# Grouped attention's output product, norm, routing and gated experts in one step, each factor of the experts on both row halves

**Trace summary.** One profiled execution on the slowest core, in us unless ns is written; L12 is line 12 of the kernel. 1 busy time (PEld: TensorE's weight loads), 2 busy tenths in 40 slices (PEclk: granted clock), 3 DMA queues, 4 the chain that ended last, 5 costly groups with the idle time before them and its releaser, 6 DMA issues. The chain is left out here.

```text
span 8342.5 us, 111322 instructions
## 1 busy us (share of the span) xinstructions
PE 6443.1 (77%) x37957; PEld 3325.0 (40%) x37957; DVE 4865.8 (58%) x11504; ACT 3507.5 (42%) x8218; POOL 1128.0 (14%) x1625
## 2 busy tenths in 40 slices
PE   4797876968778687778768787697876969678786
PEld 1243443434434344334434443343443434434443
DVE  2485654856457554676447664385645756467654
ACT  1254522735236352454425453364432735246342
POOL 0011101110022101111011110111101210111101
PEclk9888876978779787788878887798877978689787
DMA  2120013001030001200012001200013001020001
GB/s 51 39 49 1 16 34 69 17 2 30 20 70 17 16 22 33 58 9 16 21 37 56 7 16 35 62 24 1 16 35 69 17 12 25 24 64 12 16 21 36
DMA packets 239827, 245.21 MB, mean 29 GB/s; under 512 B 75228, under 2 KB 184096, under 8 KB 239040
## 3 DMA queue, kind: packets, MB, share of 16 engines
q1 hardware_dynamic: 229984, 221.70, 11.6%
q10 hardware_dynamic: 9216, 15.77, 0.7%
HBM read 158.74 MB, written 77.24 MB: 28 GB/s over the span
## 5 line engine op out<-in xcount | busy, mean ns | idle before, releaser
L832 DVE TENSOR_REDUCE partmax<-PS 114x1 f32<-114x342 f32 x5760 | 2620.2, 505 | 707.9 <-PE PS L706 559.1
L795 ACT ACTIVATE P<-PS 114x342 f32<-114x342 f32 x4192 | 1627.1, 460 | 1291.7 <-PE PS L726 882.7
L706 PE MATMUL PS<-k_pair,q_pair 96*114 96x342 bf16 (+1 forms) x1584 | 621.5, 439 | 357.8 <-PEq L52 219.8
L742 PE MATMUL PS<-P,vv 114*32 114x342 f32 x8384 | 825.1, 469 | 0.0
L795 ACT ACTIVATE gates<-PS 114x342 f32<-114x342 f32 x1424 | 553.3, 461 | 204.8 <-PE PS L726 174.5
L706 PE MATMUL PS<-FB 96*114 96x342 bf16 (+1 forms) x1584 | 540.9, 358 | 12.7 <-DVE partmax L832 11.8
L706 PEld LDWEIGHTS PS<-k_pair,q_pair 96*114 96x114 bf16 (+1 forms) x1584 | 248.9, 158 | 706.4 <-DVE partmax L832 328.1
L726 PE MATMUL PS<-q_pair,k_pair 99*114 99x342 bf16 (+1 forms) x1584 | 502.0, 327 | 0.0
L706 PE MATMUL PS<-tmp 96*114 96x342 bf16 (+1 forms) x1296 | 481.7, 409 | 18.2 <-DVE partmax L832 14.9
L1538 PE MATMUL PS<-ident,xn 114*64 114x114 f32 x432 | 92.1, 397 | 501.8 <-DVE xn L1525 501.8
L726 PE MATMUL PS<-FB 99*114 99x342 bf16 (+1 forms) x1584 | 461.6, 323 | 8.1 <-ACT P L795 4.1
(11 more groups left out here) (474 smaller groups left out, 11120.9 us busy)
## 6 DMA issues: line engine op xcount, KB each, us to landing
P<-scr_w SPq DMA_DIRECT2D x384, 171.0 KB, 3.3
scr_qa<-parts SPq DMA_DIRECT2D x16, 384.8 KB, 5.9
scr_ka<-P SPq DMA_DIRECT2D x16, 384.8 KB, 7.0
scr_qa<-parts SPq DMA_DIRECT2D x24, 256.5 KB, 8.9
scr_ka<-P SPq DMA_DIRECT2D x24, 256.5 KB, 8.4
q_pair<-scr_qa SPq DMA_DIRECT2D x32, 192.4 KB, 3.8
tmp<-scr_qa SPq DMA_DIRECT2D x32, 192.4 KB, 5.2
scr_qa<-parts SPq DMA_DIRECT2D x8, 769.5 KB, 9.8
```

The source lines that it names most:

```text
L706: last = nc.tensor.matmul(o[:, 0:CW], q[0:rows_a, t // 3, PT * (t % 3):PT * (t % 3) + PT], chunk(k[0:rows_a], kc), start=True, stop=not (m ...
L742: last = nc.tensor.matmul(accumulator(s, u), vv[:, j, 32 * v:32 * v + 32], ring(m, u), start=(j == 0), stop=(j == n_keys(stages[s][1]) - 1))
L795: nc.scalar.activation(ring(m, u), PS[0:PT, n % 3, 0:CW], ACT.Exp).then_inc(raised, 1)
L832: nc.vector.tensor_reduce(part[:, s % 2, row_of(u), t % 3, kc:kc + 1], PS[0:PT, 3 + n % 3, 0:CW], AX.X, ALU.max).then_inc(taken, 1)
```

**Old kernel.**

| | before |
|---|---|
| median of 3 runs | 8354.54 us |
| profiled execution, time | 8343.99 us |
| its span | 8342.5 us |
| TensorE busy | 6443.1 us (77%) |
| VectorE busy | 4865.8 us (58%) |
| ScalarE busy | 3507.5 us (42%) |
| GpSimd busy | 1128.0 us (14%) |
| mean granted TensorE clock | 0.822 of full speed |

**Reference program.**

```python
x = x + y @ wo.T                                    # y: the attention's output
flat = _rmsnorm(x, ln2_w).reshape(-1, Cx)
probs = jax.nn.softmax(flat @ router_w.T, axis=-1)
tp, ti = jax.lax.top_k(probs, TOPK)                 # TOPK = 2 of NE = 8
tp = tp / (jnp.sum(tp, axis=-1, keepdims=True) + 1e-09)
weights = jnp.sum(tp[..., None] * jax.nn.one_hot(ti, NE, dtype=flat.dtype), axis=1)
out = jnp.zeros_like(flat)
for e in range(NE):
    hh = jax.nn.silu(flat @ w1[e].T) * (flat @ w3[e].T)
    out = out + weights[:, e:e + 1] * (hh @ w2[e].T)
return x + out.reshape(Bx, Tx, Cx)
```

**Patch.** The eight steps become one, `grouped_tail`, in which semaphores alone order the engines. Turning, output product, norm and router logits go by chunk. The weights of the experts are laid out anew: rows 0 to 63 hold both factors' weights of the first 85 hidden features, rows 64 to 127 those of the second 85. The two halves of the first factor run side by side (`first`), and so do those of the second (`second`). `first` runs 8 units ahead of `second`; six of the first eight units stand before the transpose of the routing weights in TensorE's program. Its results stay in a ring of 10 tiles. GpSimd's product with the share covers 128 partitions, and a share's slot (5 instead of 6) is free once GpSimd has used it. `rank_top2` holds the same ranking as `route_top2` without a step of its own, and `raise_variance` the same power on GpSimd.

```diff
-            loads += [(gated_in[0:64, :, :], A["L3_ffn_w1T"].rearrange("e p n -> p e n")), (gated_in[64:128, :, :], A["L3_ffn_w3T"].rearrange("e p n -> p e n"))]
+            loads += [(gated_in[64 * g:64 * g + 64, :, 85 * part:85 * part + 85], A[name].rearrange("e p n -> p e n")[:, :, 85 * g:85 * g + 85])
+                      for g in range(2) for part, name in enumerate(("L3_ffn_w1T", "L3_ffn_w3T"))]
...
-            to_features([sq], 64, [xT[0:64, :]], pad=False)
-            token_products(64, lambda t: [(tile(x64, t), W["fo"][:, :])],
-                           lambda t0, t1, tiles: nc.vector.tensor_tensor(xn[:, t0:t1, :], xn[:, t0:t1, :], tiles, ALU.add))
-            with step("added") as (block, added):
+            grouped_tail()
+
...
+            count, F, SHARES, RING, AHEAD = 8, 85, 5, 10, 8
...
+            x_rms = gates[:, :, 0:64]
...
+            pairs = [("first", n) for n in range(AHEAD)]
+            for n in range(NU):
+                pairs += [("second", n)] + ([("first", n + AHEAD)] if n + AHEAD < NU else [])
+
+            def bank(kind, n, j):
+                return PS[0:F, 2 * (pairs.index((kind, n)) % 3) + j, 0:CW]
...
+            def shared_x(n):
+                return FB[:, 0, CW * (n % 3):CW * (n % 3) + CW]
+
+            def hid(n, j):
+                return ring[n % RING][0:F, CW * j:CW * j + CW]
...
+                    sp.wait_ge(copied, 1)
+                    sp.dma_start(shares.rearrange("e (t n) -> (e t) n", n=PT), wd_rows[0:count * NT, :]).then_inc(stored, 16)
+                    sp.wait_ge(stored, 16)
+                    for n, (c, e) in enumerate(units):
+                        if n >= SHARES:
+                            sp.wait_ge(scaled, n - SHARES + 1)
+                        sp.dma_start(share(n), scr_w[e:e + 1, CW * c:CW * c + CW].to_broadcast([128, CW])).then_inc(share_in[n % SHARES], 16)
...
+                    def first(n):
+                        c, e = units[n]
+                        free_bank("first", n)
+                        pe.wait_ge(x_high, c + 1)
+                        for j in range(2):
+                            rows = slice(64 * j, 64 * j + 64)
+                            last = nc.tensor.matmul(bank("first", n, j), gated_in[rows, e, 0:F], chunk(x2[rows], c), start=True, stop=True)
+                        last.then_inc(first_ready, 1)
+
+                    def second(n):
+                        c, e = units[n]
+                        free_bank("second", n)
+                        pe.wait_ge(scaled, n + 1)
+                        for j in range(2):
+                            rows = slice(64 * j, 64 * j + 64)
+                            last = nc.tensor.matmul(bank("second", n, j), gated_in[rows, e, F:2 * F], shared_x(n)[rows], start=True, stop=True)
+                        last.then_inc(second_ready, 1)
+
+                    def put_out(n):
+                        c, e = units[n]
+                        pe.wait_ge(weighted, 2 * n + 2)
+                        if e == 0 and c >= 2:
+                            pe.wait_ge(added, c - 1)
+                        for j in range(2):
+                            last = nc.tensor.matmul(PS[64 * j:64 * j + D, 6 + c % 2, 0:CW], gated_out[0:F, e, j, :], hid(n, j), start=(e == 0), stop=(e == count - 1),
+                                                    skip_group_check=True)
+                        last.then_inc(output, 1)
...
+                    for c in range(NC):
+                        turn_tokens(sq, c)
+                    for c in range(NC):
+                        pe.wait_ge(x_low, c + 1)
+                        for t in range(3):
+                            last = nc.tensor.matmul(PS[0:PT, 3 + c, D * t:D * t + D], tile(xT[0:64], 3 * c + t), W["fo"][:, :], start=True, stop=True)
+                        last.then_inc(projected, 1)
+                    for c in range(NC):
+                        pe.wait_ge(normed, c + 1)
+                        turn_tokens(x_rms, c)
+                    for c in range(NC):
+                        pe.wait_ge(x_low, NC + c + 1 if c < NC - 1 else 2 * NC + 1)
+                        for t in range(3 * c, 3 * c + 3):
+                            last = nc.tensor.matmul(PS[0:PT, 7, 8 * t:8 * t + 8], tile(x2[0:64], t), W["router"][:, :], start=True, stop=True)
+                    last.then_inc(logits, 1)
+                    for n in range(AHEAD):
+                        first(n)
+                        if n == 5:
+                            pe.wait_ge(routed, 1)
+                            nc.tensor.transpose(PS[0:count * NT, 6, 0:PT], wd[:, 0:count, :].rearrange("p e t -> p (e t)"), ident[0:PT, 0:PT]).then_inc(logits, 1)
+                    for n in range(NU + 2):
+                        if n < NU:
+                            second(n)
+                        if n >= 2:
+                            put_out(n - 2)
+                        if n + AHEAD < NU:
+                            first(n + AHEAD)
+                        for c in range(NC - 1):
+                            if n - 2 == (c + 1) * count + 3:
+                                fold_out(c)
+                    fold_out(NC - 1)
...
+                    for c in range(NC):
+                        act.wait_ge(x_low, NC + c + 1 if c < NC - 1 else 2 * NC + 1)
+                        nc.scalar.activation(chunk(x2[64:128], c), chunk(x2[0:64], c), ACT.Copy).then_inc(x_high, 1)
+                    act.wait_ge(shift_ready, 1)
+                    nc.scalar.activation(raised_, shifted, ACT.Exp).then_inc(raised, 1)
+                    for n in range(NU):
+                        act.wait_ge(first_ready, n + 1)
+                        if n >= RING:
+                            act.wait_ge(output, n - RING + 1)
+                        for j in range(2):
+                            nc.scalar.activation(hid(n, j), bank("first", n, j), ACT.Silu).then_inc(activated, 1)
...
+                    raise_variance(pool, variance)
+                    for n, (c, e) in enumerate(units):
+                        pool.wait_ge(share_in[n % SHARES], 16 * (n // SHARES + 1))
+                        if n >= 3:
+                            pool.wait_ge(second_ready, n - 2)
+                        if n:
+                            pool.wait_ge(scaled, n)
+                        else:
+                            pool.wait_ge(x_high, NC)
+                        nc.gpsimd.tensor_tensor(shared_x(n), chunk(x2, c), share(n), ALU.mult).then_inc(scaled, 1)
...
-                    nc.vector.tensor_tensor(h[:, :, :], h[:, :, :], xn[:, :, :], ALU.add).then_inc(added, 1)
-            normalise(xn[:, :, :], tmp[:, :, 0:64], False, 1e-6)
-            to_features([tmp[:, :, 0:64]], 64, [xT[0:64, :]], scale=rms2[:, :])
-            route_top2(W["router"][:, :], 64, True)
-            experts(8, 170, ACT.Silu, gated_in, None, True, gated_out, False)
...
+                    for c in range(NC):
+                        dve.wait_ge(turned, c + 1)
+                        nc.vector.tensor_copy(chunk(xT[0:64], c), PS[0:64, c, 0:CW]).then_inc(x_low, 1)
+                    for c in range(NC):
+                        dve.wait_ge(projected, c + 1)
+                        x = xn[:, 3 * c:3 * c + 3, :]
+                        link(nc.vector.tensor_tensor(x, x, PS[0:PT, 3 + c, 0:3 * D].rearrange("p (t n) -> p t n", n=D), ALU.add))
+                    link(nc.vector.tensor_tensor(sq[:, :, :], xn[:, :, :], xn[:, :, :], ALU.mult))
+                    link(nc.vector.reduce_sum(stat[:, 2, 0:NT], sq[:, :, :], AX.X))
+                    nc.vector.tensor_scalar(stat[:, 3, 0:NT], stat[:, 2, 0:NT], 1.0 / D, 1e-6, ALU.mult, ALU.add).then_inc(variance, 1)
+                    link(nc.vector.tensor_tensor(h[:, :, :], h[:, :, :], xn[:, :, :], ALU.add))
+                    dve.wait_ge(variance, 2)
+                    for c in range(NC):
+                        t0, t1 = 3 * c, 3 * c + 3
+                        nc.vector.tensor_tensor(x_rms[:, t0:t1, :], xn[:, t0:t1, :], bcast(stat[:, 0, t0:t1], D), ALU.mult).then_inc(normed, 1)
+                    for c in range(NC):
+                        dve.wait_ge(turned, NC + c + 1)
+                        n = CW - (c == NC - 1)
+                        nc.vector.tensor_scalar_mul(x2[0:64, CW * c:CW * c + n], PS[0:64, c, 0:n], rms2[:, :]).then_inc(x_low, 1)
+                    dve.wait_ge(x_low, NC + 1)
+                    nc.vector.tensor_copy(x2[0:64, T:TP], x2[0:64, 0:1]).then_inc(x_low, 1)
+                    dve.wait_ge(logits, 1)
+                    link(nc.vector.tensor_copy(logit, PS[0:PT, 7, 0:8 * NT].rearrange("p (t e) -> p t e", e=8)))
+                    link(nc.vector.reduce_max(stat[:, 0, 0:NT], logit, AX.X))
+                    nc.vector.tensor_tensor(shifted, logit, bcast(stat[:, 0, 0:NT], 8), ALU.subtract).then_inc(shift_ready, 1)
+                    rank_top2(dve, link, logit, raised, True).then_inc(routed, 1)
+                    dve.wait_ge(logits, 2)
```

(97 more changed lines are left out.)

**After the run.** Faster: a run takes 1.3% less time than it did.

| | before | after |
|---|---|---|
| median of 4 runs | 8351.83 us | 8238.74 us (8211.60 to 8253.33) |
| ratio after to before | | 0.9866, 95% interval 0.9845 to 0.9887 |
| profiled execution's time / its span | 8343.99 / 8342.5 us | 8241.78 / 8239.8 us |
| TensorE / VectorE busy | 6443.1 / 4865.8 us | 6463.8 / 4855.0 us |
| mean granted TensorE clock | 0.822 | 0.826 |

The kernel is 113 us faster (8351.83 less 8238.74), with a 95% interval of about 94 to 129 us. No engine's busy time changed by more than 21 us, TensorE's rose, so what went is time in which engines stood.

What follows compares the result with a forecast made beforehand. Bound by a serial chain of small operations ahead of the experts, then by TensorE, busy throughout the experts. Per pass 8.5 + 4.6 = 13 us, times 8 = 105 us, taken as 100 us: 8255 us, range 8220 to 8295.

Steps and rivals of the forecast that it cites:

- Head: Ahead of the experts, a serial chain broken by barriers sets the end; routing weights leave about 8.5 us earlier per pass.
- seven barriers: Ahead of the experts, the change takes out seven step barriers with about 0.75 us of entry wait each.
- overlap by chunk: Ahead of the experts, copies, transposes and products overlap by chunk; 3.61 us of router products no longer wait for all three.
- hides the residual addition behind GpSimd's power: Ahead of the experts, the residual addition runs behind GpSimd's power; no separate size within the 8.5 us.
- Loop: Expert loop: eight first-factor units run during ranking and transfers, so 8 x 0.57 = 4.6 us leave the loop per pass.
- The clock can take some back: TensorE's clock after the wait for the shares may cost a few microseconds per pass; 105 us was lowered to 100 us.
- The forecast's path to slower: Expert loop: pause before first share leaves TensorE at half clock throughout, some 20 us more a pass, 8510 us; chance 0.03.

**Why the prediction was right, and which sizes were off.**

The forecast was 8255 us with a range of 8220 to 8295; measured were 8238.74 us.

**The main cause of the outcome.** The change makes the kernel faster because two stretches of each of the 8 passes got shorter: the chain from the attention's last tile to the routing weights by 7.92 us (33.31 to 25.39), and the experts behind it by 4.13 us (59.49 to 55.36). That is 12.05 us a pass and 96.4 us in all; the rest of the measured 113 us isn't assigned. In the two profiled executions, whose spans differ by 102.7 us, the untouched code differs by 13.4 us, and across the six profiled kernels it differs by up to 41 us. Behind the two stretches stand the barriers that are gone, and eight first products a pass that run while the routing weights are on their way.

**Head: forecast 8.5 us, measured 7.92.** The forecast said that a serial chain of small operations, broken by barriers, sets the end there, and that seven barriers of about 0.75 us, a hidden addition and overlap by chunk shorten it. That mechanism held. With every chunk wait made a wait for all three chunks, the head grew by 2.89 us, but 0.72 of that is overlap of the residual additions with the output products that the kernel before had as well (4.18 us from first product to last addition there, 4.90 in that run). So new overlap is worth about 2.2 us, and barriers and hidden addition together about 5.7. The forecast's seven barriers (5.25 us) and hidden addition (0.76) leave 2.5 of its 8.5 us to the overlap, so the overlap was put some 0.3 us too high. With one barrier put back ahead of the router products, TensorE started 0.74 us behind the last engine to arrive, as forecast; the seven of the kernel before measure 0.73 to 0.98 us in its last pass. That kernel's head grew by 2.01 us all the same: besides the lost overlap, a barrier also waits for work that the next step does not need, here 0.52 us of ScalarE's copies.

**The mis-sized part of this term: "hides the residual addition behind GpSimd's power".** It hides it, but not for nothing. GpSimd's power takes 1.80 us in the kernel before and 2.24 us here, where VectorE's addition runs beside it:

```profile
8253.73 1.80 POOL L464 TENSOR_TENSOR stat<-stat,minus_half 114x9 f32<-114x9 f32 x1 [43.81 <-DVE stat L457]
```

The two run at the same time for 0.58 us. So 0.44 of the 0.76 us hidden come back on the path, in each of the 8 passes; the kernel's 64 other raises of a variance from the same line of code, with no such addition beside them, still take 1.80. With the overlap's 0.3 us that is more than the missing 0.58 us (8.5 less 7.92), and barriers of over 0.75 us make up for some of it. No run took the addition alone away, so that it is what slows the power is read from the trace and not tested. The Trainium skill ("GPSIMD Engine Reference", 1. Specifications) says that GpSimd shares its SBUF interfaces with VectorE and contends with VectorE instructions that have two SBUF inputs. The addition to `h` is such an instruction, and the trace agrees: 2.24 us beside it, 1.80 without.

**Loop: forecast 4.6 us, measured 4.13.** The forecast took eight first products of 0.57 us out of the loop. The timeline shows just that size: a unit takes 2.04 us with a first product and 1.47 without. With the eight products held back until the first share was there, the loop grew by 4.66 us a pass, to 60.02. The running ahead is thus the whole gain of the loop, and the new layout gives none by itself. It lets both halves of the first factor run side by side without a routing weight. Of the missing 0.47 us (4.6 less 4.13), 0.33 lie ahead of the loop's first product, which starts 6.35 us behind the routing copy instead of 6.02. In one of the 8 passes the store of the routing weights took 3.17 us instead of 1.47, which alone makes 0.21 of it; why it did is open. From the loop's first product to the last addition it is 49.02 us instead of 53.47, 4.45 less and close to the forecast.

**"The clock can take some back".** This step missed. The forecast speaks of a few microseconds a pass but takes off 5 us in all, 0.6 a pass. Hardly anything was taken back against the kernel before, as that one started its loop at half clock too: for 4.11 us from the loop's first product, against 4.24 after the change (means of 8 passes). The last pass of the kernel before:

```profile
8280.77:8284.77 4.00, 3.96 (x14) 2.20 (x16) 1.01 (x2) 1.11 (x3) 2.33 (x3) 0.50 0.57 125
8284.77:8288.77 4.00, 4.00 (x28) 1.53 (x24) 2.36 (x5) 2.30 (x6) 1.82 (x3) 1.00 0.38 96
```

The early products don't carry the full clock to the loop. It is not the wait for the first share that first takes it away, though. In the changed kernel's last pass TensorE stood 1.77 us for the ranking, and the clock fell at 8177.0, while the last early products still ran:

```profile
8173.60:8176.90 3.30, 1.53 (x11) 0.59 (x9) 2.42 (x9) 1.48 (x4) 0.00 (x0) 1.00 0.00 0
8177.00:8178.20 1.20, 1.17 (x6) 0.09 (x2) 0.00 (x0) 0.80 (x2) 0.00 (x0) 0.50 0.12 27
```

In five of the 8 passes it fell before the early products had ended, in three within 1.3 us behind them. The wait of 3.5 to 6.8 us for the share then kept it down: with that wait filled by matmuls whose results are not used, the clock fell in seven of 8 passes all the same, but it had risen to 1.00 again when the loop began, and from the first product that needs a share to the last addition the loop took 47.03 us instead of 49.02. The whole stretch fell by only 1.14 us, as the first share came later there and the filling itself ran in part at half clock. So the clock is a loss that both kernels have, not one that the change adds. The Trainium skill ("TensorE: Matmul & The Clock Gate", What's actually happening) says that the gate falls to 1.2 GHz when TensorE is idle and rises to 2.4 GHz under steady work; the trace agrees, with 0.50 after the 4.48 us in which TensorE stood and 1.00 once the loop had run 4.6 us.

**The forecast's path to slower** was half clock for the whole loop. It didn't come: in the last pass the mean clock was 0.91 from the routing copy on, against 0.92 in the kernel before. The rows of the kernel's other expert stage, at 0.50 well behind its wait, had made it thinkable.

**What to carry to other kernels.**

Where a stage waits for a small result (here routing weights, by way of memory), look for the part of its work that doesn't read that result and issue it first; what is gained is that part's own engine time, 0.57 us a unit here, and no more than the wait can hold. When barriers are counted, add to each one's own 0.7 to 1.0 us what it makes the next step wait for without need. When overlap is counted, look first how much of it the kernel already has. Work hidden behind GpSimd can slow it: price it by a row in which both run.

**What the runs showed of the hardware.**

- GpSimd's power on 114x9 elements took 1.80 us alone and 2.24 us beside a VectorE addition of two SBUF operands (114x576), 0.44 us more.
- Filling the wait for the share didn't keep TensorE's clock, it brought it back sooner. In the last pass of the kernel with the filled wait, TensorE had stood 2.74 us for the ranking at clock 1.00 and worked 1.2 us; the clock then showed 0.50 from 8149.3 to 8152.6 and 1.00 from 8152.7 on, with TensorE working all the while.
- The store of the routing weights took 1.47 us up to the first load behind it in most passes, and 2.6 to 3.2 us in one of 8 of the changed kernel, two of 8 without chunk overlap and five of 8 with the filled wait. The cause is open.
- In the loop, where groups on TensorE's row halves and column halves alternate, a unit takes 2.04 us. Three groups of four passes that follow without a break take 2 x 0.285 = 0.57 us each, 1.71 in all. The groups start 0.64, 0.68 and 0.72 us apart. The Trainium skill ("TensorEngine Tiling (Array Packing)", Key Properties) says that a change of tiling mode drains TensorE. These starts agree with it, but no run isolates it: in the kernel with the filled wait a group started 0.64 us ahead of the next where neither it nor the one before was of the other kind, so a short break alone can cost as much.
